# Graph layers of gathers and window sums: index lists held in SBUF, and 24 early chunks in place of 28

### What is the reference?

```python
def L0(h, src, dst, weight, bias):
    norm_src = rsqrt(max(segment_sum(ones, src), 1))      # histogram of src
    norm_dst = rsqrt(max(segment_sum(ones, dst), 1))
    agg = segment_sum((h * norm_src[:, None])[src], dst) * norm_dst[:, None]
    return relu(agg @ weight + bias)

def L1(h, src, dst, sh, edge_feat, W1, b1, W2, b2, si_w0, si_w1):
    w = (relu(edge_feat @ W1 + b1) @ W2 + b2).reshape(e, 4, 8, 8)
    s_e, v_e = h[src][:, :8], h[src][:, 8:].reshape(e, 8, 3)
    m0 = ALPHA * (s_e * sh0 @ w_000 + C110 * (v_e . sh1) @ w_110)
    m1 = ALPHA * ((s_e @ w_011) x sh1 + (v_e * sh0) @ w_101)
    out = segment_sum([m0, m1], dst)
    return out + SI_SCALE * (h through si_w0, si_w1)

x = x + L0(relu(layernorm(x)), ...)
x = x + L1(relu(layernorm(x)), ...)
```

### Which lines change?

The indices of all chunks (`src_i`) are held in SBUF, in a buffer that the split table takes later, and those of the chunks taken alone in a second one (`alone_i`) behind the early chunks. ScalarE copies the 8 columns of a chunk into its slot when the slot's gathers have landed; only the first four chunks of each layer are still loaded by DMA. The list is loaded again for the second layer. The edge features, the edge's four factors and the keys are loaded two chunks at a time. The early chunks are 24 instead of 28, with 12 iterations beside them, and 136 chunks come alone; each early chunk but the first four also waits until TensorE has used a number of histogram batches of 104. The rest of accumulator b is cleared once the last indices are copied.

```diff
-EARLY = 28
+EARLY = 24
...
+PAIRS = RING // 2
+ALONE = EARLY + RING * A_ITERS
...
-        dst_i, src_i, src_p, src_b, src_r = (acc_a[:, k * T_ALL:(k + 1) * T_ALL].bitcast(I32) for k in range(5))
+        dst_i, src_p, src_b, src_r = (acc_a[:, k * T_ALL:(k + 1) * T_ALL].bitcast(I32) for k in range(4))
+        src_i = split_s[:, :, :, :].rearrange("p a k w -> p (a k w)")[:, 0:2 * T_ALL].bitcast(I32)
+        alone_at = early_at + EARLY * TILES * FEAT
+        alone_i = acc_b[:, alone_at:alone_at + T_ALL - ALONE * TILES].bitcast(I32)
+        assert alone_at + T_ALL - ALONE * TILES <= ACC_W
...
         idx_in = [sem(f"idx_in{j}") for j in range(RING)]
-        sh_in = [sem(f"sh_in{j}") for j in range(RING)]
-        ef_in = [sem(f"ef_in{j}") for j in range(RING)]
+        idx_copied = [sem(f"idx_copied{j}") for j in range(RING)]
+        alone_in = sem("alone_in")
+        sh_in = [sem(f"sh_in{p}") for p in range(PAIRS)]
+        ef_in = [sem(f"ef_in{p}") for p in range(PAIRS)]
...
+            sp.dma_start(alone_i, src_all[:, ALONE * TILES:]).then_inc(alone_in, 16)
...
-            def load0(i):
-                for j in range(RING):
-
-                    sp.wait_ge(gathered[j], GATH * (i + 1))
-                    sp.dma_start(idx[:, j, :], load_from(src_chunks, RING * i + RING + j)).then_inc(idx_in[j], 16)
-
-            def load_key(c, j):
-
-                row = src_rows[c:c + 1, MADE * P:] if isinstance(c, int) else src_rows[bass.ds(c, 1), MADE * P:]
-                sp.dma_start(keys[:, j, :], row.to_broadcast([P, P])).then_inc(keys_in[j], 16)
-
-            def load1(i, alone):
-                for j in range(RING):
-
-                    sp.wait_ge(gathered[j], landed1(i, alone))
-                    sp.dma_start(idx[:, j, :], load_from(src_chunks, RING * i + (EARLY + RING + j))).then_inc(idx_in[j], 16)
-                    if alone:
-                        sp.wait_ge(key_ready, number(i, j) + 1)
-                        load_key(RING * i + (EARLY + RING + j), j)
+            def load_keys(pair, p):
+
+                row = src_made[pair:pair + 1, :] if isinstance(pair, int) else src_made[bass.ds(pair, 1), :]
+                sp.dma_start(keys[:, 2 * p:2 * p + 2, :].rearrange("p j e -> p (j e)"),
+                             row.to_broadcast([P, 2 * P])).then_inc(keys_in[p], 16)
+
+            def next_keys(i):
+                for p in range(PAIRS):
+
+                    sp.wait_ge(key_ready, number(i, 2 * p + 1) + 1)
+                    load_keys(PAIRS * i + ((EARLY + RING) // 2 + p), p)
             def load_from(dram, c):
                 return dram[c] if isinstance(c, int) else dram[bass.ds(c, 1)].rearrange("a p k -> (a p) k")
-            with sp.Fori(0, EARLY_ITERS - 1) as i:
-                load0(i)
-
             sp.dma_start(early_src, src_rows[0:1, :].to_broadcast([P, CHUNK])).then_inc(early_src_in, 16)
-            load0(EARLY_ITERS - 1)
             sp.wait_ge(bounds_done, 2)
             for k in range(2):
                 sp.dma_start(bounds[k:k + 1, :].rearrange("a (q s) -> (a q) s", s=2), mm_c[:, k, :]).then_inc(bounds_out, 16)
@@ -373,21 +370,30 @@
                 "(k p b) f -> p k (b f)", p=P, b=GROUP)).then_inc(whole_in, 16)
             sp.dma_start(whole[0:(NODES - full * P * GROUP) // GROUP, full, :], table1[full * P * GROUP:, :].rearrange(
                 "(p b) f -> p (b f)", b=GROUP)).then_inc(whole_in, 16)
-            with sp.Fori(0, A_ITERS) as i:
-                load1(i, False)
             sp.wait_ge(added1, A_UNITS)
-            for j in range(RING):
-                load_key(EARLY + RING * A_ITERS + j, j)
+            for p in range(PAIRS):
+                load_keys(ALONE // 2 + p, p)
             with sp.Fori(A_ITERS, REG_ITERS - 1) as i:
-                load1(i, True)
+                next_keys(i)
             for j in range(RING):
                 sp.wait_ge(gathered[j], landed1(REG_ITERS - 1, True))
                 sp.dma_start(idx[:, j, :], src_chunks[j]).then_inc(idx_in[j], 16)
-                sp.dma_start(sh[:, j, :, :], sh_chunks[j].rearrange("p (t d) -> p t d", d=4)).then_inc(sh_in[j], 16)
+
+            def load_sh(pair, p):
+                sp.dma_start(sh[:, 2 * p:2 * p + 2, :, :].rearrange("p j t d -> p (j t d)"),
+                             load_from(sh_pairs, pair)).then_inc(sh_in[p], 16)
+
+            def load_ef(pair, p):
+                sp.dma_start(ef[64 * p:64 * p + 64, :], load_from(edge_pairs, pair)).then_inc(ef_in[p], 16)
+
+            for p in range(PAIRS):
+                load_sh(p, p)
+            sp.wait_ge(row_made, M_ALL)
+            sp.dma_start(src_i, src_all).then_inc(src_loaded, 16)
             sp.wait_ge(mid_ready, BLOCKS)
-            for j in range(RING):
-                sp.dma_start(ef[32 * j:32 * j + 32, :], edge_t[j]).then_inc(ef_in[j], 16)
+            for p in range(PAIRS):
+                load_ef(p, p)
...
-                for j in range(RING):
-                    c = RING * i + j
+                for p in range(PAIRS):
+                    c = RING * i + (2 * p + 1)
+                    pair = PAIRS * i + (PAIRS + p)
                     sp.wait_ge(hidden_psum, 2 * c + 2)
-                    sp.dma_start(ef[32 * j:32 * j + 32, :], load_from(edge_t, c + RING)).then_inc(ef_in[j], 16)
-                    sp.wait_ge(gathered[j], landed2(i))
-                    sp.dma_start(idx[:, j, :], load_from(src_chunks, c + RING)).then_inc(idx_in[j], 16)
+                    load_ef(pair, p)
                     sp.wait_ge(messages_ready, c + 1)
-                    sp.dma_start(sh[:, j, :, :].rearrange("p t d -> p (t d)"),
-                                 load_from(sh_chunks, c + RING)).then_inc(sh_in[j], 16)
+                    load_sh(pair, p)
...
-            def gather(i, table, iteration, free, tiles=TILES):
+            def gather(i, table, listed, count, free, tiles=TILES):
                 for j in range(RING):
-                    pool.wait_ge(idx_in[j], 16 * (iteration + 1))
+                    pool.wait_ge(listed[j], count)
                     free(RING * i + j, j)
...
-            gather(0, x_rows, 0, kept_four_before)
+            def with_batches(i):
+                at = [HBATCH * j // EARLY - 8 for j in range(RING)]
+
+                def free(c, j):
+                    kept_four_before(c, j)
+                    pool.wait_ge(hist_used, HBATCH // EARLY_ITERS * i + at[j])
+                return free
+
+            gather(0, x_rows, idx_in, 16, kept_four_before)
             with pool.Fori(1, EARLY_ITERS) as i:
-                gather(i, x_rows, i, kept_four_before)
+                gather(i, x_rows, idx_copied, i, with_batches(i))
             pool.wait_ge(table1_out, 16 * TABLE_PARTS)
-            gather(EARLY_ITERS, table1, EARLY_ITERS, kept_four_before)
+            gather(EARLY_ITERS, table1, idx_copied, EARLY_ITERS, kept_four_before)
             beside = used_in(0, len(UNITS), [UNITS.index((0, j)) for j in range(RING)])
             alone = used_in(A_UNITS, RING, range(RING))
             with pool.Fori(0, A_ITERS - 1) as i:
-                gather(i, table1, i + (EARLY_ITERS + 1), beside(i))
-            gather(A_ITERS - 1, table1, A_ITERS + EARLY_ITERS, beside(A_ITERS - 1), taken(True))
+                gather(i, table1, idx_copied, i + (EARLY_ITERS + 1), beside(i))
+            gather(A_ITERS - 1, table1, idx_copied, A_ITERS + EARLY_ITERS, beside(A_ITERS - 1), taken(True))
             with pool.Fori(0, REG_ITERS - A_ITERS - 1) as i:
-                gather(i, table1, i + (EARLY_ITERS + 1 + A_ITERS), alone(i), taken(True))
+                gather(i, table1, idx_copied, i + (EARLY_ITERS + 1 + A_ITERS), alone(i), taken(True))
             pool.wait_ge(table2_out, 16 * BLOCKS)
-            over_iterations(pool, lambda i: gather(
-                i, table2, i + ITERS, lambda c, j: wait(pool, d_ready, c - RING + 1)))
+            def used_messages(c, j):
+                wait(pool, d_ready, c - RING + 1)
+
+            gather(0, table2, idx_in, 32, used_messages)
+            with pool.Fori(1, ITERS) as i:
+                gather(i, table2, idx_copied, i + (ITERS - 1), used_messages)
...
+            def copy_idx(table, c, j):
+
+                act.activation(idx[:, j, :], table[:, bass.ds(c * TILES, TILES)], ACT.Copy).then_inc(idx_copied[j], 1)
+
             def keep(i):
                 for j in range(RING):
                     act.wait_ge(gathered[j], GATH * (i + 1))
+                    copy_idx(src_i, RING * i + (RING + j), j)
                     dest = early[:, bass.ds((RING * i + j) * (TILES * FEAT), TILES * FEAT)]
                     act.activation(dest.rearrange("p (t f) -> p t f", f=FEAT), g[:, j, :, 0:FEAT],
                                    ACT.Copy).then_inc(kept, 1)
...
-            with act.Fori(0, EARLY - 1) as e:
-                next_sources(e)
+            def next_idx(i, j, is_alone, table, first):
+
+                act.wait_ge(gathered[j], landed1(i, is_alone))
```

(60 more changed lines are left out.)

### What does the profiler show before the change?

The page is one execution under the profiler, slowest core; times in us unless marked ns, Lnnn a source line. Parts: engine busy times, 40 slices in busy tenths (PEclk is TensorE's granted clock), DMA queues, the critical chain, the costliest instruction groups (busy, mean ns, idle before and its releaser), DMA issues.

```text
span 4208.1 us, 74496 instructions
## 1 busy us (share of the span) xinstructions
PE 3355.0 (80%) x19562; PEld 2269.2 (54%) x19563; DVE 2868.4 (68%) x6134; ACT 746.4 (18%) x2424; POOL 3155.1 (75%) x3210
## 2 busy tenths in 40 slices
PE   4654444448888887777799999999999999999998
PEld 3543444434444443333466666666666666666666
DVE  9995444446666665555587777777777777777776
ACT  0000000010000000000433332333333333333332
POOL 7767777777777777777677777777777777777775
PEclk9996555568888888888899999999999999999998
DMA  2011111111111111111111111111111111111110
GB/s 54 14 33 55 38 38 38 38 27 21 23 23 22 22 23 22 21 22 22 24 30 29 28 28 28 29 29 28 28 28 30 28 28 28 30 28 28 28 29 18
DMA packets 238296, 119.48 MB, mean 28 GB/s; under 512 B 148880, under 2 KB 226065, under 8 KB 238161
## 3 DMA queue, kind: packets, MB, share of 16 engines
q0 software_dynamic: 102528, 52.70, 7.5%
q1 hardware_dynamic: 124969, 48.99, 5.2%
q10 hardware_dynamic: 10768, 17.44, 1.3%
HBM read 113.94 MB, written 4.92 MB: 28 GB/s over the span
## 4 chain that ended last, share of the span: by engine, by line
POOL 61%; issue 24%; DVE 9%; PE 2%; DVEq 2%; DMA 1%; POOLq 1%; ACT 0%; SPq 0%; ACTq 0%
POOL g L431 61%; DVE acc_b L858 4%; PE ps L644 1%; DMA g<-table,idx 1%; PE ps L676 1%; PE ps L610 1%; DVE prod_a L962 0%; DVE prod_a L971 0%; DVEq L858 0%; DVEq L926 0%; DVEq L925 0%; DMA x<-x_rows 0%; DVE hn L1098 0%; DVE xc L816 0%; DVE onehot L909 0%
## 5 line engine op out<-in xcount | busy, mean ns | idle before, releaser
L431 POOL DMA_INDIRECT g<-table,idx x2980 | 2934.9, 985 | 954.6 <-issue 902.2
L729 PE MATMUL ps<-w_s,hid 128*128 128x256 f32 x3328 | 883.5, 411 | 58.9 <-DVE prod_a L1162 51.6
L729 PEld LDWEIGHTS ps<-w_s,hid 128*128 128x128 f32 x3328 | 634.6, 201 | 498.3 <-issue 347.0
L644 PE MATMUL ps<-split_s,prod_a 128*128 128x512 bf16 x1736 | 594.0, 428 | 72.6 <-DVE prod_a L962 70.6
L1167 DVE TENSOR_REDUCE msg_b<-prod_b 128x128 f32<-128x1024 f32 x416 | 502.5, 1208 | 0.0
L558 ACT ACTIVATE q<-g,sh 128x32 f32<-128x32 f32 x1664 | 375.4, 308 | 707.9 <-DMA g<-table,idx 707.8
L717 PE MATMUL ps<-ef,w_s 32*64 32x512 f32 x832 | 467.0, 642 | 6.6 <-issue 6.0
L610 PE MATMUL ps<-onehot,g 128*33 128x68 f32 x2880 | 265.7, 261 | 250.7 <-issue 181.8
L610 PEld LDWEIGHTS ps<-onehot,prod_a 128*128 128x128 f32 x3328 | 397.3, 192 | 96.7 <-issue 91.2
L610 PE MATMUL ps<-onehot,prod_a 128*128 128x68 f32 x3328 | 406.3, 275 | 52.5 <-issue 47.4
L921 DVE TENSOR_TENSOR acc_a<-acc_a,ps 33x68 f32 (+1 forms) x416 | 90.1, 217 | 503.2 <-PE ps L610 407.1
(11 more groups left out here) (127 smaller groups left out, 2792.1 us busy)
## 6 DMA issues: line engine op xcount, KB each, us to landing
g<-table,idx POOLq DMA_INDIRECT x2980
ef<-edge_t SPq DMA_DIRECT2D x208, 128.0 KB
ef<-src_rows ACTq DMA_DIRECT2D x27, 512.0 KB
prod_b<-src_rows SPq DMA_DIRECT2D x124, 64.0 KB, 2.9
idx<-src_chunks SPq DMA_DIRECT2D x416, 4.0 KB
g<-x_rows,idx POOLq DMA_INDIRECT x224
sh<-sh_chunks SPq DMA_DIRECT2D x208, 16.0 KB, 1.6
table<-hn ACTq DMA_DIRECT2D x5, 320.0 KB, 3.5
```

What stands on the lines that cost most here:

```text
L431: pool.indirect_dma_start(out=g[:, j, t, 0:FEAT], out_offset=None, in_=table, in_offset=bass.IndirectOffsetOnAxis(ap=idx[:, j, t:t + 1], a ...
L644: mm = pe.matmul(ps[:, R_BANK + b, :], source[:, b, k, :], split[n][:, k, :], start=(k == 0 and n == 0), stop=(k == GROUPS - 1 and n == 2))
L729: mm = pe.matmul(w_ps[h][:, t, :], hid[:, h, P * t:P * t + P], w2_s[:, :], start=True, stop=True)
```

### How fast was the old version?

| | |
|---|---|
| time, median of 3 | 4215.09 us (4214.27 to 4218.66) |
| the profiled execution | 4209.9 us, span 4208.1 us |
| busy: PE, PEld, DVE | 3355.0 us (80%), 2269.2 us (54%), 2868.4 us (68%) |
| busy: ACT, POOL | 746.4 us (18%), 3155.1 us (75%) |
| chain that ended last | POOL 61%, issue 24%, DVE 9%, PE 2% |
| GpSimd's waits | issue 969.9 us, table1 and table2 being written 37.3 us, VectorE 15.1 us, indices 2.4 us |

### What was expected?

GpSimd's gathers were taken to bound the kernel almost from end to end: 4215 + 24 (gathers behind the barrier) - 1 (smaller contention) = 4238 us, taken as 4236, 8 times in 10 between 4192 and 4246 us.

### What happened to the run time?

The edit cost 4.9% of the run time.

| | before | after |
|---|---|---|
| time, median of 8 | 4214.63 us (4207.67 to 4219.04) | 4420.6 us (4415.61 to 4423.54) |
| ratio | | 1.0489, 95% interval 1.0478 to 1.0501 |
| span of the profiled execution | 4208.1 us | 4417.3 us |

The account below looks back on a forecast made before the run.

Parts of the forecast that it names:

- GpSimd sets the end almost throughout: Whole kernel: GpSimd bounds it almost end to end, with 3,204 gathers of 0.985 us plus 0.30 us before the next.
- Contention between GpSimd and VectorE: Histogram ahead of the barrier: VectorE sets when table1 is written; smaller contention with GpSimd may give 1 us.
- a gather of 2.65 us: Long gather ending 0.8 us after a large VectorE operation; taken as sign that VectorE causes the excess over 0.95 us.
- Fewer early chunks turn into a longer wait at the barrier and 24 us behind it: First layer: 32 fewer gathers lengthen the barrier wait from 18 to about 59 us; behind it -83 + 107 = +24 us.
- TensorE and VectorE are busy for at most 80% behind the barrier: First layer behind the barrier: both engines busy for at most 80%, so they don't take over from GpSimd.
- The index copies by ScalarE and the loads by two chunks bring nothing: Index loads that go away stand on no wait of GpSimd, and ScalarE has room for copies; no gain entered.
- The rival that a gather's excess over 0.95 us came from the sync queue's DMA issues: 3,000 gathers at about 1.27 instead of 1.29 us give back 60 us, about 4180 us; no separate chance stated.

### Why was the prediction wrong?

**The main cause.** The change is 206 us slower because one gather of GpSimd was held for 231 us, from 60.41 us until VectorE's histogram was over. It was the first behind the new wait for histogram batches. Of the difference of 209.2 us between the profiled spans 185.6 us are the later start of the first gather from table1 (494.88 instead of 309.30 us), and 23.6 us are what lies behind it, with 20 more gathers. The waiting itself was 9.62 us. With the wait alone taken out of the changed kernel it took 4224.8 us, beside 4203.75 us for the kernel before on the same chip; with the wait and 24 early chunks put into the kernel before, and nothing else of the change, 4422.0 us.

**How it comes about.** While VectorE makes the histogram's one-hots it issues one operation behind the other for 255 us. In the kernel before GpSimd was in step with it: from 38 us on each of its 202 gathers there began 0.005 to 0.024 us ahead of the start of a VectorE operation, took 0.95 us and cost VectorE 0.03 us. The wait broke this step: the next gather began inside an operation, 0.173 us ahead of the next one, and 751 operations (some 94 batches of 8) passed it by. Three measurements show that VectorE's unbroken run holds the gather, and not the semaphore it waited for. With VectorE pausing for 1.98 us in every two batches, the batch wait kept, no gather beside the histogram took over 3.6 us. With GpSimd pausing for 2.83 us only because it waited for ScalarE's copies, in the kernel before, a gather was held for 248.9 us. And a held gather ended 0.82 us after VectorE's last operation, behind 231 us as behind 3.26 us.

**What stays open** is why such a gather is held for the whole run and not for one operation. To begin inside an operation isn't enough: with VectorE's pauses 45 gathers did, 40 of them waited for that operation alone (0.96 to 1.19 us in all) and 5 until the pause; in the kernel before one did at 35.89 us, and took 1.19 us. To come behind a wait isn't enough: of the 45 ten did, and none was held. The place within the operation isn't it either, as two gathers at the same place took 3.25 and 1.14 us. What the runs show is that in all three kernels in which GpSimd paused beside the unbroken run the gather behind the first pause was held until the run ended. Whether other operations of VectorE than these one-hots can hold one so long wasn't tried.

The Trainium skill, "SBUF — State Buffer", section "Who interferes with whom", says that a VectorE instruction with two SBUF inputs contends with a GpSimd instruction that reads SBUF; its section "Summary: rules for kernel authors" says of such a pair that the second one to issue fully blocks until the first finishes. By that rule the one-hots (two bf16 inputs in SBUF) and the gathers (an index column in SBUF) contend, and the trace agrees that they do: a VectorE operation took 0.436 instead of 0.410 us beside a gather. On the length the measurement decides, in both directions: a VectorE operation that began behind a gather was 0.03 us longer, not held for the gather's 0.95 us, and the hold of 231 us outlasted hundreds of VectorE instructions, not one.

**Point by point.**

- GpSimd sets the end almost throughout: right. Its later start at the barrier came through to the end in full.
- Contention between GpSimd and VectorE, which entered the sum only as 1 us that smaller contention may give back: this is the step that failed. It came to 231 us for one gather. About 1 us itself came: without the batch wait the first gather from table1 began at 308.3 us with 24 early chunks and at 309.0 us with 28. The forecast took the early gathers as 0.985 us each wherever they begin, and gave the new wait for histogram batches no price at all, though it put GpSimd at a new time beside VectorE's densest stretch. It even had the sign: a gather of 2.65 us that ended 0.8 us after a VectorE operation. That was read as a price paid once for one operation; in an unbroken run of operations it can be paid for the whole run. It was the hold that cost, not the waiting: with VectorE's pauses GpSimd stood 82.9 us in the batch waits and still waited 47.66 us at the barrier.
- Fewer early chunks turn into a longer wait at the barrier and 24 us behind it: right. Without the batch wait GpSimd stood 57.5 us there (59 forecast), and the kernel was 17 to 31 us slower; with 28 early chunks as well this was gone (ratio 1.000, 0.999 to 1.0009). The reading that TensorE and VectorE are busy for at most 80% behind the barrier was a little low, as TensorE was busy for 82% from 1000 to 1200 us (164.81 us); it changed nothing.
- The index copies by ScalarE and the loads by two chunks bring nothing: right. With these alone left of the change, 4202.94 beside 4203.75 us. The rival that a gather's excess over 0.95 us came from the sync queue's DMA issues is refuted: with 408 index loads gone a gather took 982 instead of 985 ns on average.

### What carries over to other kernels?

Before a wait is put ahead of a gather of GpSimd, look at what VectorE does at that time: beside operations that follow each other without a gap the gathers were cheap here as long as GpSimd stayed in step, and one pause could cost the rest of the stretch. Look in the timeline for the longest single instruction of GpSimd and not at its busy share, which read 100% in the stretch where it stood in one gather. Pauses in VectorE free the gather but cost their own time (two batches 7.0 instead of 4.9 us), and fewer gathers ahead of a barrier at which GpSimd already waits only move work behind it.

### What did the hardware show that was not expected?

A gather was held for 231.08, 231.07 and 248.90 us by VectorE operations of 0.35 to 0.41 us each, and ended 0.82 us after the last of them. The same distance, 0.81 to 0.83 us, stands behind each shorter wait for a one-hot operation. In the kernel before it follows a single long operation too: the gather at 14.69 us, beside a TENSOR_TENSOR of 3.49 us, took 3.51 us and ended 0.82 us after it, while beside a TENSOR_REDUCE of 3.48 us three gathers took 0.94 to 0.95 us each.

```profile
10.12 3.48 DVE L814 TENSOR_REDUCE stat<-x 128x100 f32<-128x3200 f32 x1 [7.49 <-DMA x<-x_rows]
...
12.19 0.95 POOL L431 DMA_INDIRECT g<-x_rows,idx  x1 [0.30 <-issue]
...
13.89 3.49 DVE L816 TENSOR_TENSOR xc<-x,stat 128x3200 f32<-128x3200 f32 x1
14.69 3.51 POOL L431 DMA_INDIRECT g<-x_rows,idx  x1 [0.30 <-issue]
```

In step, the two streams ran together for 250 us at a loss for VectorE of 2% (a batch of 2.50 instead of 2.45 us) and none for GpSimd. By these figures the step holds itself: VectorE alone would be faster than two gathers, so it runs into GpSimd's next start each time and is delayed by 0.03 us. A gather that is late by one operation falls into it, as at 35.89 us. The section "Who interferes with whom" of the Trainium skill's page "SBUF — State Buffer" says that issue order decides who blocks. The trace agrees on who waits: beside the one-hots no gather that began up to 0.03 us ahead of an operation was late, and each of the others waited at least for the end of the operation it began in. For how long, one operation or the whole stage, issue order alone doesn't decide here.
